# A decoder layer on eight cores: per-engine orders from a table of time slots in place of one common list

## The edit

The common list is replaced by a table. `AT` gives each operation of a group one or more slots, `BEGIN` gives each group a start, and `ONCE` holds operations that occur once. `order(...)` sorts the operations of one engine by start plus slot, and each engine walks its own sorted list; slots are compared within an engine only. The three chained sums of a block become three steps with a semaphore each, so that other work can stand between them. The projection of a block becomes two half-block steps. The steps of the rotary embedding of the key, the scaling of the output codes and the splits become separate too, with semaphores of their own. The centring of the first group moves from ahead of the loop into the order, the "hold" steps go, and so do the special lists of the first and last groups. The factor 128 ** -0.5 moves into a second pair of rotary tables for the queries, so the scaling of the row maxima and the scale in the exponential go. On SyncE, only the load for group 3 still waits for the rotated keys.

```diff
-def schedule():
...
+AT = {
+    "project": (0.00, 0.86, 3.84, 4.99, 10.38, 10.63, 10.85, 11.89, 11.89, 12.97, 16.19, 16.33),
+    "scale": (0.46, 4.31, 9.21, 11.08, 16.59, 17.01),
+    "sum": (13.09, 16.04, 18.55, 18.13, 18.67, 18.96, 21.24, 21.98, 23.73,
+            22.02, 24.75, 26.44, 27.15, 28.33, 29.40, 30.42, 31.57, 32.82),
+    "center": (11.28, 16.34, 20.14),
+    "center_out": (45.27,),
+    "scale_low": (51.31,),
+    "scale_high": (65.00,),
+    "cross_k": (31.34,),
+    "cos_k": (40.71,),
+    "swap_k": (31.34,),
+    "finish_k": (43.87,),
+    "cross_q": (-20.00, -19.72),
+    "cos_q": (24.50, 37.31),
+    "swap_q": (13.23, 22.57),
+    "finish_q": (-19.99, -0.96),
+    "scores": (34.67,),
+    "top": (48.80,),
+    "exp": (38.90, 39.75),
+    "inverse": (51.56,),
+    "normalise": (15.19,),
+    "turn_v": (43.01,),
+    "copy_v": (46.23,),
+    "turn_p": (45.57,),
+    "copy_p": (46.29,),
+    "values": (51.03, 56.65),
+    "split_high": (52.57, 61.02),
+    "split_low": (67.71, 72.76),
+    "output": (57.89, 62.10, 67.46, 74.84),
+    "load": (-22.30,),
+}
+BEGIN = (-23.80, -3.95, 15.73, 35.48, 55.26, 75.11, 94.90, 114.77)
+ONCE = {"mask": 8.41, "context": 146.57, "context_turned": 100.92, "context_low": 126.18, "context_turned_low": 150.94}
+
+
+def order(*names):
+
+    steps = [(BEGIN[g] + at, name, g, i) for name in names if name in AT for g in range(NKV) for i, at in enumerate(AT[name])]
+    steps += [(ONCE[name], name, 0, 0) for name in names if name in ONCE]
+    return [step[1:] for step in sorted(steps)]
...
-                table[:, m, :].unsqueeze(1).unsqueeze(1).to_broadcast([P, 2, SEQS, SEQ]), ALU.mult)
+                table[:, 2 + m, :].unsqueeze(1).unsqueeze(1).to_broadcast([P, 2, SEQS, SEQ]), ALU.mult)
...
-                                                   bias=top[:, par, n:n + 1], scale=float(HD) ** -0.5,
-                                                   accum_out=total[:, par, n:n + 1])
+                                                   bias=top[:, par, n:n + 1], accum_out=total[:, par, n:n + 1])
...
-                center(0, n)
-            for i in range(len(X_HALVES), PIECES):
-                center(0, i)
...
+            for what, g, i in order("center", "sum", "center_out", "scale_low", "scale_high", "cross_k", "cos_k", "cos_q",
+                                    "finish_k", "top", "inverse", "split_low"):
...
+                elif what == "sum":
+
+                    block_i, c = i // REST, i % REST + 1
+                    n = BLOCKS * g + block_i
+                    out = part[:, n % 3, 0, :]
+                    if c == 1:
+                        done = first_sum
+                        dve.wait_ge(act_scaled, n + 1)
+                    elif c == 2:
+                        done = second_sum
+                        dve.wait_ge(first_sum, n + 1)
+                        dve.wait_ge(sums, 2 * n + 2)
...
+                        done = block_sum
+                        dve.wait_ge(second_sum, n + 1)
...
-                    dve.wait_ge(top_ready, 2 * g + 1)
-                    nc.vector.tensor_scalar(top[:, par], top[:, par], float(HD) ** -0.5, None,
-                                            ALU.mult).then_inc(top_ready, 1)
...
-                    pe.wait_ge(dve_scaled, before // 2 * REST + (1, REST)[before % 2])
+                    pe.wait_ge(block_sum if before % 2 else first_sum, before // 2 + 1)
...
-            for what, g, i in steps:
+            for what, g, i in order("project", "scores", "turn_v", "turn_p", "values", "output"):
...
-                elif what == "hold":
-
-                    if g == 0:
-                        hold_clock(idle, ps_o, i)
-                    else:
-                        free_bank(2 * BLOCKS * NKV + 1)
-                        hold_clock(idle, ring[1], i)
...
+    key = np.stack([np.concatenate([np.cos(f), np.cos(f)]), np.concatenate([np.sin(f), -np.sin(f)])], axis=1)
+    return np.concatenate([key, key * HD ** -0.5], axis=1).astype(np.float32)
```

More of the change, by code:

```diff
@@ L46 @@
 BLOCKS = REP + 2
-REST = KC - 1
 K, V = 4, 5
 QUERY = (0, 1, 2, 3)
-S_ROWS_AT = K
+REST = KC - 1
 BLOCK_W = KC * HD
@@ L152, in decoder_layer @@
         xl = sb("xl", [P, KC, TOK], F16)
-        table = sb("table", [P, 2, SEQ], F32)
+        table = sb("table", [P, 4, SEQ], F32)
         ident = sb("ident", [P, P], F32)
@@ L229, in decoder_layer @@
         res_in, const_in, scale_in, s32_in = sem("res_in"), sem("const_in"), sem("scale_in"), sem("s32_in")
-        ctx_in, small_in = sem("ctx_in"), sem("small_in")
+        ctx_in, ctx_turned_in, small_in = sem("ctx_in"), sem("ctx_turned_in"), sem("small_in")
         consts, xh_ready, xl_ready, centered = sem("consts"), sem("xh_ready"), sem("xl_ready"), sem("centered")
-        sums, act_scaled, dve_scaled = sem("sums"), sem("act_scaled"), sem("dve_scaled")
+        sums, act_scaled = sem("sums"), sem("act_scaled")
+        first_sum, second_sum, block_sum = sem("first_sum"), sem("second_sum"), sem("block_sum")
         q_rotated, q_crossed, q_final = sem("q_rotated"), sem("q_crossed"), sem("q_final")
         q_swapped = [sem("q_swapped0"), sem("q_swapped1")]
-        k_rotated, k_swapped, k_final = sem("k_rotated"), sem("k_swapped"), sem("k_final")
+        k_crossed, k_rotated, k_swapped, k_final = sem("k_crossed"), sem("k_rotated"), sem("k_swapped"), sem("k_final")
         scores, top_ready, exp_ready = sem("scores"), sem("top_ready"), sem("exp_ready")
@@ L313, in _ @@
             sp.dma_start(s_parts[0].rearrange("m g (h n) -> (g h) m n", h=REP), s16[:]).then_inc(s_sent, 16)
-            for what, g, i in steps:
-                if what == "project" and i == S_ROWS_AT:
-                    if g == 0:
[L318 to L323, removed]
-                    sp.wait_ge(k_rotated, g + 1)
[L326 to L335, removed]
+            for g in range(NKV):
+                if g == 0:
+                    sp.wait_ge(s_sent, 16)
+                if g >= 2:
+                    sp.wait_ge(wo_scaled, g - 1)
+                sp.dma_start(s_rows[:, g % 2], s_parts[:, :, g, :].to_broadcast([P, 2, OUT_W])).then_inc(s_in[g % 2], 16)
+                if g == 2:
+                    sp.dma_start(r2[:], x_nat).then_inc(res_in, 16)
+                if g == 3:
+                    sp.wait_ge(k_rotated, g + 1)
+                    sp.dma_start(c32, ctx_nat).then_inc(ctx_in, 16)
+                if g == 4:
+                    sp.dma_start(ct[:], ctx_tr).then_inc(ctx_turned_in, 16)
+                if g == 5:
+                    sp.dma_start(ag[:], a_gate).then_inc(small_in, 16)
+                    sp.dma_start(au[:], a_up).then_inc(small_in, 16)
+                    sp.dma_start(ad[:], a_down.to_broadcast([P, HID])).then_inc(small_in, 16)
             for j in range(TILES):
@@ L365, in _ @@
             nc.gpsimd.tensor_tensor(s16[:, 1, :], s_unit[:], s_top[:], ALU.subtract).then_inc(s_split, 1)
-            for what, g, i in steps:
+            for what, g, i in order("load", "cross_q", "finish_q", "normalise", "context_low", "context_turned_low"):
                 par = g % 2
[L368 to L371, removed]
+                if what == "load":
+                    if g + LOADED_AHEAD < NKV:
+                        load_qkv(g + LOADED_AHEAD)
+                    if g + LOADED_AHEAD < NKV + 1:
                         load_out(g + LOADED_AHEAD - 1)
-                    if i in (QUERY[0], QUERY[2]) and 0 <= 2 * (g - 5) + i // 2 < len(f_in):
-                        load_ffn(2 * (g - 5) + i // 2)
+                    for n in (2 * (g - 5), 2 * (g - 5) + 1):
+                        if 0 <= n < len(f_in):
+                            load_ffn(n)
                 elif what == "cross_q":
-                    pool.wait_ge(dve_scaled, REST * (BLOCKS * g + QUERY[2 * i + 1] + 1))
+                    pool.wait_ge(block_sum, BLOCKS * g + QUERY[2 * i + 1] + 1)
                     if g == 0:
@@ L392, in _ @@
                                             ALU.mult).then_inc(pn_ready, 1)
[L395 to L398, removed]
+                elif what == "context_low":
+                    pool.wait_ge(ch_ready, 1)
+                    nc.gpsimd.tensor_tensor(cl[:], c32, ch[:], ALU.subtract).then_inc(cl_ready, 1)
+                elif what == "context_turned_low":
+                    pool.wait_ge(cth_ready, 1)
+                    nc.gpsimd.tensor_tensor(ctl[:], ct[:], cth[:], ALU.subtract).then_inc(ctl_ready, 1)
             for n in range(3 * TILES):
@@ L429, in _ @@
             act.wait_ge(scale_in, 16)
-            for what, g, i in steps:
+            for what, g, i in order("scale", "mask", "exp", "swap_q", "swap_k", "copy_v", "copy_p", "split_high", "context",
+                                    "context_turned"):
                 par = g % 2
-                if what == "project":
+                if what == "scale":
                     n = BLOCKS * g + i
                     if n >= 3:
```

(144 more changed lines are left out.)

19 lines of the change are left out of this document (7 added, 12 removed).

## What the kernel has to compute

```python
def _dequant(codes, scales):                       # 128 rows share a scale
    w = codes.astype(jnp.float32) - 8.0
    return w * jnp.repeat(scales, GS, axis=0)
...
q = hidden_states @ _dequant(q_codes, q_scales)    # 512 -> 32 heads x 128
k = hidden_states @ _dequant(k_codes, k_scales)    # 512 ->  8 heads x 128
v = hidden_states @ _dequant(v_codes, v_scales)
...
q = _rope(q)
k = _rope(k)
...
scores = jnp.einsum('bhqd,bhkd->bhqk', q, k) * scale + mask   # scale = 128 ** -0.5
attn = jax.nn.softmax(scores, axis=-1)
out = jnp.einsum('bhqk,bhkd->bhqd', attn, v)
...
return out @ _dequant(o_codes, o_scales)
```

## Where the time went without the edit

| what | before |
|---|---|
| time, median of 3 runs (lowest to highest) | 270.1 us (269.77 to 270.35) |
| profiled execution, its own time | 268.84 us |
| its span, slowest core (all cores) | 266.9 us (262.8 to 266.9) |
| busy over the span: PE / DVE / ACT / POOL | 79% / 73% / 49% / 34% |
| busy between 100 and 120 us: PE / DVE / ACT / POOL | 15.84 / 17.65 / 10.43 / 8.07 us |
| granted TensorE clock in 15-38, 38-60, 60-80, 80-140 us | 0.84, 0.53, 0.92, 1.00 |
| mean DMA share in the same stretches | 1.01, 1.03, 0.63, 0.72 to 0.79 |
| last matmul of the output product (L834) starts | 195.1 us |

### Its profile

How to read it: one execution, slowest core, us unless ns; L and a number is a source line. 1 busy time by engine, 2 the same in 40 slices (tenths; PEclk the granted TensorE clock), 3 DMA queues, 4 the chain that set the end, 5 groups by cost and what they waited for, 6 DMA issues and landing times.

```text
span 266.9 us, 4532 instructions; the slowest of 8 cores (262.8 to 266.9 us)
## 1 busy us (share of the span) xinstructions
PE 211.3 (79%) x1512; PEld 136.3 (51%) x1512; DVE 195.5 (73%) x379; ACT 129.6 (49%) x372; POOL 90.6 (34%) x97
## 2 busy tenths in 40 slices
PE   6465763899878778778778796868899997899990
PEld 2243441575465465465455474543335666677760
DVE  0378889577898898898898898847287878643365
ACT  2425273307627527527527518435228987733330
POOL 7313426221632632633623624514614333000001
PEclk9659795557999999999999889999999999999998
DMA  5999999998279389489859666400000000000002
GB/s 122 170 169 172 175 181 160 176 172 211 53 137 205 93 140 152 132 141 209 170 69 218 150 120 124 93 0 2 0 0 2 1 4 2 0 2 0 2 0 79
DMA packets 8085, 26.76 MB, mean 100 GB/s; under 512 B 1184, under 2 KB 1632, under 8 KB 8064
## 3 DMA queue, kind: packets, MB, share of 16 engines
q0 software_dynamic: 3744, 14.81, 34.0%
q1 hardware_dynamic: 3696, 11.35, 18.2%
q10 hardware_dynamic: 624, 0.33, 0.7%
HBM read 40.71 MB, written 0.59 MB: 155 GB/s over the span
## 4 chain that ended last, share of the span: by engine, by line
PE 32%; issue 26%; DVE 17%; POOL 10%; ACT 8%; DMA 5%; ACTq 1%; POOLq 0%; DVEq 0%
POOL q_js L301 5%; DVE part L597 5%; DMA mask<-in_mask_d 5%; PE ring L902 4%; PE ps_o L875 3%; POOL pn L390 3%; ACT q_sw L465 2%; PE acc L953 2%; ACT prob L455 2%; PE acc L954 2%; PE acc L925 2%; PE ring L944 2%; PE acc L832 2%; PE ring L945 2%; PE ps_s L911 2%
## 5 line engine op out<-in xcount | busy, mean ns | idle before, releaser
L812 PE MATMUL ring<-xh,w 128*128 128x256 f16 x192 | 52.1, 301 | 32.3 <-DVE part L597 23.8
L597 DVE SCALAR_TENSOR_TENSOR part<-ring,sc_qkv,part 128x256 f32<-128x256 f32 x96 | 46.1, 481 | 13.4 <-ACT part L438 8.3
L813 PE MATMUL ring<-xl,w 128*128 128x256 f16 x192 | 52.0, 301 | 0.0
L812 PEld LDWEIGHTS ring<-xh,w 128*128 128x128 f16 x192 | 20.4, 106 | 50.2 <-DVE part L597 28.7
L301 POOL TENSOR_TENSOR q_js<-q_all,table 128x512 f32<-128x512 f32 x16 | 25.8, 1610 | 52.4 <-DVE q_all L597 52.4
L438 ACT ACTIVATE part<-ring,sc_qkv 128x256 f32<-128x256 f32 x48 | 22.1, 478 | 22.3 <-PE ring L813 20.8
L465 ACT ACTIVATE q_sw<-q_js 64x512 f32<-64x512 f32 x32 | 20.1, 629 | 22.1 <-POOL q_js L301 21.6
L832 PE MATMUL acc<-wo,oh 128*128 128x512 f16 x64 | 25.1, 393 | 2.9 <-DVE ol L656 2.8
L385 POOL TENSOR_TENSOR q_rot<-q_rot,q_sw 128x512 f32<-128x512 f32 x16 | 21.4, 1335 | 16.5 <-DVE q_rot L301 16.5
L491 ACT ACTIVATE oh<-ps_o 128x512 f16<-128x512 f32 x15 | 8.9, 594 | 34.1 <-PE ps_o L875 32.6
L875 PE MATMUL ps_o<-pt,vt 64*128 64x256 f32 x60 | 18.8, 438 | 8.3 <-ACT pt L485 8.3
(11 more groups left out here) (130 smaller groups left out, 474.5 us busy)
## 6 DMA issues: line engine op xcount, KB each, us to landing
s_rows<-s_parts SPq DMA_DIRECT2D x8, 1024.0 KB, 12.7
w<-in_w_qkv POOLq DMA_DIRECT2D x6, 768.0 KB, 22.0
wo<-in_w_out POOLq DMA_DIRECT2D x8, 512.0 KB, 20.3
w<-in_w_ffn POOLq DMA_DIRECT2D x5, 768.0 KB, 11.8
w<-in_w_qkv POOLq DMA_DIRECT2D x6, 256.0 KB, 12.7
x<-in_x_t SPq DMA_DIRECT2D x2, 256.0 KB, 5.8
r<-in_x_nat SPq DMA_DIRECT2D x1, 512.0 KB, 4.2
x<-in_ctx_nat SPq DMA_DIRECT2D x1, 512.0 KB, 4.5
```

Of the source, the lines that this page charges most:

```text
L597: nc.vector.scalar_tensor_tensor(out if c == KC - 1 else part[:, n % 3, 0, :], bank[:, c % 2 * TOK:(c % 2 + 1) * TOK], sc_qkv[:, g, i, c:c ...
L812: nc.tensor.matmul(out, lhs, xh[:, c, :], start=True, stop=False)
L813: m = nc.tensor.matmul(out, lhs, xl[:, c, :], start=False, stop=True)
```

## On the chip

New time over old: 0.8975, so faster.

With the change the kernel takes 242.2 us (median of 4 runs, 241.86 to 245.92) against 270.1 us: a ratio of 0.8975, with a 95% interval of 0.8937 to 0.9013. The range of 251 to 268 us did not hold it. Now and then a run is some per cent slower, with the cores of one die at a lower clock; ratios leave such runs out, and so does the time of the run with the sums put together, where three of five were of that kind.

A forecast was written before the change was run, and what follows sets the result against it. The prediction held no single engine full, VectorE busiest but partly waiting in the fixed order, with TensorE tied to it by a ring of three banks. It summed 270 - 9 + 2 - 3 to about 260 us, between 251 and 268.

The forecast's parts named there:

- The range of 251 to 268 us: Whole kernel: predicted time range around 260 us; chances given were faster 0.85, the same 0.05, slower 0.10.
- If all of it went, 17.5 us; I expect half, 18.8 us.: Steady key/value group of 20.09 us: without VectorE's waits and maxima scaling 17.5 us; half the saving expected, about 18.8 us.
- the scaling of the maxima: VectorE's scaling of the row maxima in each steady group: 0.5 us, removed because the query tables carry the factor.
- the ring of three banks: Steady group: ties TensorE, busy a little under 16 us, to VectorE, so only half the saving was expected.
- 2 to 3 us of other VectorE work: Steady group: VectorE work that the new table puts in front of most of its waits, about 2 to 3 us.
- The full sum of 17.5 us: Steady group if all savings came: 20.09 - 1.7 (ahead of sums) - 0.4 (ahead of reciprocal) - 0.5 (maxima scaling).
- the 1.7 us of idle time ahead of them: Steady group: VectorE's waiting ahead of the chained sums, said to be mostly for ScalarE's first scaled part, about 1.7 us.
- Over some seven group periods that is 9 us.: Self-attention: the saving from 20.09 to about 18.8 us a group, over some seven group periods, gives 9 us.
- 2 us for the drain, 3 us back at the start.: Pipeline's ends: deeper drain after the last scores costs 2 us; first groups running closer together give 3 us back.
- The other side: Slower case: just-in-time centring and the ring keep a group at 20 us, lower-clock drain adds 4 us: 274 us, chance 0.10.

## Afterwards

### Why the prediction was wrong on the size

**VectorE bounds the steady part, and orders of their own take its waits away.** The prediction held that VectorE is the busiest engine, that it waits in a fixed order, and that separate orders take these waits away. That was right, and it is the main cause. With everything of the change but the order, the kernel took 262.8 us; with the order, 242.2 us. The order is worth 20.6 us, the rest of the change 6.9 us. In a steady group (the time from one reduction of the scores to the next in the middle of the self-attention) VectorE's idle time fell from 2.35 us (17.74 us busy of 20.09) to 0.07 us (17.22 of 17.29).

**"If all of it went, 17.5 us; I expect half, 18.8 us."** This is the step that failed. The prediction took the old group of 20.09 us, subtracted all waits and the scaling of the maxima, and then halved the saving. A steady group gave 2.8 us, not 1.3, and came to 17.29 us. The halving had no row behind it, only the thought that the ring of three banks ties TensorE to VectorE. In the steady group of the changed kernel VectorE waits for no other engine, so the ring did not hold it back. That fits the 2 to 3 us of other VectorE work that the prediction itself had counted ahead of most waits.

**The full sum of 17.5 us was near in part by luck.** It had the waits for other engines (1.48 us measured) and the scaling (0.5 us). It had the sums only as 0.6 us: of the 1.7 us of idle time ahead of them, 1.1 us was waiting for ScalarE and the rest lay between the sums of a block. It left out the 1.1 us by which the sums got shorter beyond that, and the 1.2 us by which three other operations together got longer as GpSimd's work fell beside them. These two nearly cancel.

**The gap inside a chain of sums was not seen as a cost of its own.** A sum behind its own predecessor started 0.55 us after it, beside other work 0.39 us. With the three sums of a block put together again in the changed kernel it took 253.3 us: keeping them apart is worth about 11 us there, and a group takes 18.86 us with them together, 17.29 us with them apart.

**Spreading the sums is worth this only where the other engines' orders fit.** In the common list of before, spread on VectorE alone, they made the kernel 9.8 us slower than with the sums together (272.6 against 262.8 us). The sums got shorter, but ScalarE's order then kept its results back longer, and more of VectorE's work fell beside GpSimd's. With the attention's second half moved 8 slots earlier against the projections on every engine, the kernel took 277.0 us, since TensorE ran no projection for 6 us and VectorE waited.

**"Over some seven group periods that is 9 us."** The seven intervals gave 24.4 us. Four steady ones gave 11.4 us, where the halved saving makes 5.2. The first two gave 7.6 us: in the kernel before, VectorE waited 2.80 and 1.74 us there for the first group's attention values, and TensorE's granted clock was 0.73 against 0.91 after; how much of the 7.6 us each of these made was not tested. The last interval gave 5.5 us, 19.65 to 14.17. The prediction charged it as a steady period, but no further group's projections and sums fill it, and the deeper order lets it shorten.

**"2 us for the drain, 3 us back at the start."** The drain cost nothing: from the last reduction of the scores to the second residual sum it took 15.39 us instead of 16.02, and TensorE, without the clock-holding matmuls, had outputs of the group before to do and a granted clock of 1.00. The first reduction came 1.6 us earlier, inside what had been allowed for closer first groups.

**The scaling of the maxima was priced too high for the new order.** It was taken at 0.5 us a group from the old trace, where GpSimd ran beside it. Put back into the changed kernel it cost 0.19 us a group and 1.4 us in all.

**The other side.** The prediction's way to a slower kernel was a group that stays at 20 us because weights are centred just before they are used, and a drain at a lower clock. The group took 17.29 us, and the drain's granted clock was 1.00.

### What to carry to other kernels

When the busiest engine waits a little in many places of a list that all engines share, give each engine an order of its own and look for other work of that engine to put in front of each wait; then the whole of the waits can go, and halving the sum needs a row behind it like any other term. Steps that wait for the engine's own last result cost more than their length shows: compare the distance of their starts with that of independent neighbours. An order has to fit on all engines at once, so after moving one engine's work, read which engine's fixed order now keeps the next result back.

### What the runs showed of the hardware

GpSimd work can multiply the time of a VectorE instruction, by where it falls in time. In the changed kernel the key's cosine product, with both inputs in SBUF, takes 1.49 us where its twin takes 0.41. The timeline of VectorE,

```profile
89.15 0.41 DVE L614 TENSOR_TENSOR k_js<-k_all,table 128x256 f32<-128x256 f32 x1
...
95.87 1.49 DVE L614 TENSOR_TENSOR k_rot<-k_all,table 128x256 f32<-128x256 f32 x1
...
100.31 2.12 DVE L604 TENSOR_TENSOR wo<-wo,s_rows 128x2048 f16<-128x2048 f16 x1
```

and that of GpSimd:

```profile
95.70 1.38 POOL L290 TENSOR_TENSOR q_js<-q_all,table 128x512 f32<-128x512 f32 x1 [0.42 <-DVE q_all L589]
100.07 1.27 POOL L371 TENSOR_TENSOR q_rot<-q_rot,q_sw 128x512 f32<-128x512 f32 x1 [2.99 <-DVE q_rot L290]
```

The product began 0.17 us after GpSimd's began and ended 0.28 us after GpSimd's ended; the scaling of the output codes, 1.21 us long elsewhere, began 0.24 us after GpSimd's sum began, ended 1.09 us after that ended and took 2.12 us. The sums, which read one input from PSUM, kept their 0.47 us throughout. The Trainium skill, "SBUF — State Buffer", section "Who interferes with whom", says that a VectorE instruction with two SBUF inputs contends with a GpSimd instruction that reads SBUF, and that the one issued second is blocked until the first is done; the trace agrees. The 1.1 and 0.9 us of these two are what the new order still pays in each group. The old order paid too, elsewhere: the low scaling of the output codes took 2.02 us there and takes 1.21 now, and the scaling of the maxima took 0.52 instead of 0.17.

In the steady part of the changed kernel the DMA share is 0.99 at 184 GB/s, up from 0.78 at 151 GB/s, and the median load of the scale rows lands after 18.3 us instead of 12.7. On the profiled core no wait of VectorE in the four steady groups ends with a transfer. But one does in the group after them:

```profile
143.21 1.23 DVE L600 TENSOR_TENSOR wo_low<-wo,s_rows 128x2048 f16<-128x2048 f16 x1 [2.13 <-issue]
```

The view names no releaser, but this operation needs the scale rows, and the trace has their load issued at 119.75 us and landed at 143.13, 0.08 us before it starts. On five of the other cores the same operation waits 0.7 to 1.5 us already between the sixth and the seventh reduction, and starts 0.08 us after such a landing each time. That interval takes 18.06 to 21.18 us on six of the eight cores, in part for this and in part for stretches at a lower clock (0.72 from 110 to 120 us on core 3). So the transfers begin to bound the kernel.
